# Layer-0 update and layer 1 as one stage, in a two-layer transformer kernel on eight cores

## The diff under test

`pe_upd`, `act_upd`, `dve_upd`, `pool_upd`, `sp_upd` and `pe_ln1`, `act_ln1`, `dve_ln1` go. Layer 1 now does the update itself, four token tiles for each chunk: chunk 0 ahead of its W1, chunk ci+1 within chunk ci, in two pairs of tiles that stand between W1 groups. The statistics are taken by tokens (`bn_stats`), and the normalized values are turned. Wo and W2 give tokens on the partitions (the activations are the stationary operand, the weights move), so residual, gate and output need no turn; the output is written in 128x512 pieces. K, V and R alternate group by group with part of W1 behind them. The weight stream has 12 buffers, of which 11 are filled while experts still run, and carries `wo` too. A core of the diff (waits and small helpers are cut):

```diff
-NPOOL = 6
+NPOOL = 12
...
-    g.dma_start(out=t.wo_sb[:], in_=aps["wo"]).then_inc(s["wo"], 16)
...
+        if NT - 19 <= j < NT - 19 + N_EARLY:
+            sp_weight(sp, t, s, dram, j - (NT - 19))
+        if NT - 5 <= j < NT - 1:
+            it = j - (NT - 5)
+            sp.dma_start(out=t.x1[0][:, it, :], in_=xtok[it]).then_inc(s["l1c"], 16)
...
+def split(ci):
+    return (16, 24) if ci == 0 else (8, 20)
...
+def pe_update(te, t, s, ci, pair):
...
+    w = [weight(te, t, s, "wo", ci, 8 * pair + ic)[:]... for ic in range(8)]
+    for it in (2 * pair, 2 * pair + 1):
...
+        for hf in range(2):
+            ps = t.pb[4 * (it % 2) + hf]
+            for ic in range(8):
+                last = te.matmul(ps, t.atile[:, ic, ks(it)], w[ic][:, half(hf)],
+                                 start=(ic == 0), stop=(ic == 7))
...
+def pe_turned(te, t, s, ci):
+    for it in range(4):
+        te.wait_ge(s["a_xb"], 4 * ci + it + 1)
...
+        for kc in range(8):
+            last = te.transpose(ps[:, ks(kc)], t.xn_bf[:, it, ks(kc)], t.eye_bf[:])
...
+    te.wait_ge(s["v_xt"], 4 * ci + 4)
     for kc in range(8):
...
+        for it in range(4):
+            last = te.transpose(t.pb[BANK_T[kc]][:, ks(it)], t.xt_tok[:, it, ks(kc)], t.eye[:])
...
+def pe_kvr(te, t, s, ci):
+    te.wait_ge(s["v_mx"], 8 * ci + 8)
+    for oc in range(8):
+        for kind, src, b, sem, free, old in (
+                ("wk", t.mixk, 2, "p_k", "v_sk", 4), ("wv", t.mixv, 4, "p_v1", "v_sv", 6),
+                ("wr", t.mixr, 6, "p_r", "a_sg", 8)):
...
+def pe_out(te, t, s, ci):
...
+        for kc in range(8):
+            last = te.matmul(t.pb[4 + hf], t.rkv[:, kc, ks(it)], w[kc][:, half(hf)],
+                             start=(kc == 0), stop=(kc == 7))
...
+    for hf in range(2):
...
+        for k in range(16):
+            w2 = weight(te, t, s, "w2", ci, 16 * hf + k)[:]...
+            for i in range(2):
+                ic = 2 * k + i
+                for it in range(4):
+                    last = te.matmul(t.pb[4 * hf + it], t.h1[:, ic, ks(it)], w2[:, half(i)],
+                                     start=(ic == 0), stop=(ic == 31))
...
 def pe_l1(te, t, s):
-    wait_upd(te, s)
-    pe_ln1(te, t, s, 0)
+    pe_update(te, t, s, 0, 0)
+    pe_update(te, t, s, 0, 1)
+    pe_turned(te, t, s, 0)
     for ci in range(NTC):
+        a, b = split(ci)
+        more = ci + 1 < NTC
+        pe_w1(te, t, s, ci, 0, a)
+        pe_kvr(te, t, s, ci)
+        if more:
+            pe_update(te, t, s, ci + 1, 0)
+        pe_w1(te, t, s, ci, a, b)
+        if more:
+            pe_update(te, t, s, ci + 1, 1)
+        pe_w1(te, t, s, ci, b, 32)
+        if more:
+            pe_turned(te, t, s, ci + 1)
+        pe_out(te, t, s, ci)
...
 def dve_l1(v, t, s):
...
     for ci in range(NTC):
         if ci + 1 < NTC:
+            dve_combine(v, t, s, ci + 1, 0)
+            dve_combine(v, t, s, ci + 1, 1)
+        dve_kvr(v, t, s, ci)
+        if ci + 1 < NTC:
+            dve_update(v, t, s, ci + 1, 0)
+            dve_update(v, t, s, ci + 1, 1)
+            dve_combine(v, t, s, ci + 1, 2)
+            dve_combine(v, t, s, ci + 1, 3)
+            dve_update(v, t, s, ci + 1, 2)
+            dve_update(v, t, s, ci + 1, 3)
+            dve_norm(v, t, s, ci + 1)
+            dve_mixes(v, t, s, ci + 1)
+        dve_out(v, t, s, ci)
...
+def pool_l1(g, t, s, xtok, out, dram):
+    wait_experts(g, s)
+    for m in range(4):
+        for k in range(2):
+            gather_y(g, t, s, dram, m, k)
+        load_sh(g, t, s, dram, m)
     for ci in range(NTC):
         if ci + 1 < NTC:
+            g.wait_ge(s["p_uo"], 8 * (ci + 1))
+            g.dma_start(out=t.atile[:], in_=dram["aout"][:, :, qs(ci + 1)]).then_inc(s["at"], 16)
+            if ci >= 1:
+                g.wait_ge(s["out"], 128 * ci)
+            for it in range(4):
+                m = 4 * (ci + 1) + it
+                g.dma_start(out=t.x1[(ci + 1) % 2][:, it, :], in_=xtok[m]).then_inc(s["xu"], 16)
+            for it in range(4):
+                m = 4 * (ci + 1) + it
+                for k in range(2):
+                    gather_y(g, t, s, dram, m, k)
+                load_sh(g, t, s, dram, m)
+        for n in range(8):
+            it, hf = n % 4, n // 4
+            g.wait_ge(s["v_o"], 8 * ci + n + 1)
+            g.dma_start(out=out[4 * ci + it][:, half(hf)],
+                        in_=t.x1[ci % 2][:, it, half(hf)]).then_inc(s["out"], 16)
```

More of the change, by code:

```diff
@@ L219, in alloc_routing, with alloc_small @@
     t.wbase = sb(nc, lay, "wbase", [128, NST], F32)
+def alloc_small(nc, lay, t):
+    t.l1vecs = sb(nc, lay, "l1vecs", [128, 7, 8], F32)
+    t.b1 = sb(nc, lay, "b1", [128, 32], F32)
+    t.decay = sb(nc, lay, "decay", [128, 8], F32)
+    t.first = sb(nc, lay, "first", [128, 8], F32)
+    t.carry_s = sb(nc, lay, "carry_s", [128, 8], F32)
+    t.carry_x = [sb(nc, lay, f"carry_x{i}", [128, 8], F32) for i in range(2)]
+    t.st1 = [sb(nc, lay, f"st1{i}", [128, 2, 6], F32) for i in range(2)]
+    t.mv1 = [sb(nc, lay, f"mv1{i}", [128, 4, 2], F32) for i in range(2)]
+    t.rs1, t.nmr, t.rr1, t.ln1, t.ln2, t.v2, t.rs2 = [
+        [sb(nc, lay, f"{n}{i}", [128, 4], F32) for i in range(2)]
+        for n in ("rs1", "nmr", "rr1", "ln1", "ln2", "v2", "rs2")]
+    t.small_end = lay.mark()
@@ new lines, in alloc_l1 @@
+def alloc_l1(nc, lay, t, early_at):
+    rp = region(lay, t.rows_at)
+    t.pool = [sb(nc, rp, f"pool{i}", [128, 8, 128], BF16) for i in range(N_EARLY)]
+    assert rp.mark() <= t.base
+    re = region(lay, early_at)
+    t.x1 = [sb(nc, re, "x1a", [128, 4, 1024], F32)]
+    t.atile = sb(nc, re, "atile", [128, 8, QG], BF16)
+    t.early_end = re.mark()
+    rs = region(lay, t.small_end)
+    t.ya, t.yb, t.sh = [[sb(nc, rs, f"{n}{i}", [128, 1024], F32) for i in range(2)]
+                        for n in ("ya", "yb", "sh")]
+    gx_at = rs.mark()
+    t.xn_bf = sb(nc, rs, "xn_bf", [128, 4, 1024], BF16)
+    t.g = [sb(nc, region(lay, gx_at + 2048 * i), f"g{i}", [128, 512], F32) for i in range(4)]
+    assert rs.mark() <= early_at
+    r = region(lay, t.early_end)
+    for i in range(N_EARLY, NPOOL):
+        t.pool.append(sb(nc, r, f"pool{i}", [128, 8, 128], BF16))
+    t.x1.append(sb(nc, r, "x1b", [128, 4, 1024], F32))
+    t.xnb = sb(nc, r, "xnb", [128, 8, TC], BF16)
+    xt_at = r.mark()
+    t.xt_tok = sb(nc, r, "xt_tok", [128, 4, 1024], F32)
+    t.s1 = sb(nc, region(lay, xt_at), "s1", [128, 4, 1024], F32)
+    t.xtk = [sb(nc, r, f"xtk{i}", [128, TC + 1], F32) for i in range(4)]
+    t.dif = [sb(nc, r, f"dif{i}", [128, TC], F32) for i in range(3)]
+    t.mixk, t.mixv, t.mixr, t.rkv = [sb(nc, r, n, [128, 8, TC], BF16)
+                                     for n in ("mixk", "mixv", "mixr", "rkv")]
+    t.b2 = sb(nc, r, "b2", [128, 1024], F32)
+    h_at = r.mark()
+    t.h1 = sb(nc, r, "h1", [128, 32, TC], BF16)
+    rt = region(lay, h_at + H_FREE * TC * 2)
+    t.S, t.sk = [[sb(nc, rt, f"{n}{i}", [128, TC], F32) for i in range(2)] for n in ("S", "sk")]
+    t.R = [sb(nc, rt, f"R{i}", [128, TC], F32) for i in range(2)]
+    assert rt.mark() <= r.mark()
@@ L313, in alloc_all @@
[L313 to L359, removed]
@@ L364 @@
+    alloc_l1(nc, lay, t, re.mark())
+    rc = region(lay, t.early_end)
+    n0 = (t.w_at - rc.pos) // 4096
+    t.ykeep = [sb(nc, rc if i < n0 else rw, f"ykeep{i}", [128, 1024], F32) for i in range(NKEEP)]
+    assert rc.pos <= t.w_at
 L0_INPUTS = ["xtok", "wkv", "wq", "wo", "kdec", "vdec", "qdec", "krope", "krope_p",
@@ L1306, in pool_first_weights @@
         gather_dn(g, t, s, dram, 0, c, top)
+WLIST = (("wo", 8), ("w1", 32), ("wk", 8), ("wv", 8), ("wr", 8), ("wo1", 8), ("w2", 32))
+N_WL = 104
+WAT = {"wo": 0, "w1": 8, "wk": 40, "wv": 48, "wr": 56, "wo1": 64, "w2": 72}
 def wsrc(aps, i):
[L1310 removed]
+    for name, n in WLIST:
         if i < n:
@@ L1373, in wait_experts @@
     e.wait_ge(s["p_d"], N_STEP)
[L1376 to L1399, removed]
@@ new lines, in split, with weight_stream @@
+def split(ci):
+    return (16, 24) if ci == 0 else (8, 20)
+def weight_stream():
+    out = [("wo", 0, k) for k in range(16)]
+    for ci in range(NTC):
+        a, b = split(ci)
+        out += [("w1", ci, k) for k in range(a)]
+        out += [(kind, ci, k) for k in range(8) for kind in ("wk", "wv", "wr")]
+        if ci + 1 < NTC:
+            out += [("wo", ci + 1, k) for k in range(8)]
+        out += [("w1", ci, k) for k in range(a, b)]
+        if ci + 1 < NTC:
+            out += [("wo", ci + 1, k) for k in range(8, 16)]
+        out += [("w1", ci, k) for k in range(b, 32)]
+        out += [("wo1", ci, k) for k in range(8)]
+        out += [("w2", ci, k) for k in range(32)]
+    return out
@@ new lines, with weight_used, sp_weight @@
+STREAM = weight_stream()
+PLACE = {w: n for n, w in enumerate(STREAM)}
+DONE = {"w1": ("p_w1", 32), "wk": ("p_k", 8), "wv": ("p_v1", 8), "wr": ("p_r", 8), "w2": ("p_w2", 32)}
+def weight_used(e, s, n):
+    kind, ci, k = STREAM[n]
+    if kind == "wo":
```

(289 more changed lines are left out.)

506 lines of the change are left out of this document (110 added, 396 removed).

## The program it belongs to

```python
def reference(x, ...):
    xn = layernorm(x)
    s = L0_attn(xn)                       # ... @ W_o
    g = silu(L0_ffn(xn))                  # prob0*y[slot0] + prob1*y[slot1] + shared
    x = x + s * g                         # "the update"
    xn = layernorm(x)
    # layer 1, attention part
    xt = layernorm(xn) * ln_w + ln_b
    x_prev = shift_by_one_token(xt)
    K = (xt*mk + x_prev*(1-mk)) @ Wk.T
    V = (xt*mv + x_prev*(1-mv)) @ Wv.T
    R = sigmoid((xt*mr + x_prev*(1-mr)) @ Wr.T)
    S[t] = S[t-1]*decay + K[t]            # scan over tokens
    s = xn + (R * (S*first + K) * V) @ Wo.T
    # layer 1, FFN part
    g = silu(relu(xn @ W1 + b1) @ W2 + b2)
    return x + s * g
```

## Where the time went without the edit

| what | before |
|---|---|
| median of 3 runs | 3500.55 us (3500.06 to 3637.39) |
| profiled execution, its own time | 3534.49 us |
| span of its slowest core (core 5) | 3532.9 us |
| granted TensorE clock, mean of that core | 0.892 |
| TensorE busy / VectorE busy | 2713.4 us (77%) / 1292.3 us (37%) |
| last expert matmuls to first W1 matmuls | 2345.87 to 2596.26 us |
| TensorE busy in 2600 to 2700 us / clock | 95.19 us / 0.98 |
| TensorE busy in 2700 to 2850 us / clock | 108.01 of 150 us / 0.85 |
| TensorE busy in 2550 to 2600 us / clock | 16.98 of 50 us / 0.57 |

### One profiled run, no edit

The page is one execution under the profiler, slowest core; times in us unless marked ns, Lnnn a source line. Parts: engine busy times, 40 slices in busy tenths (PEclk is TensorE's granted clock), DMA queues, the critical chain, the costliest instruction groups (busy, mean ns, idle before and its releaser), DMA issues.

```text
span 3532.9 us, 38859 instructions; the slowest of 8 cores (3506.9 to 3532.9 us)
## 1 busy us (share of the span) xinstructions
PE 2713.4 (77%) x12596; PEld 1241.7 (35%) x12596; DVE 1292.3 (37%) x1849; ACT 778.6 (22%) x1117; POOL 653.4 (18%) x808
## 2 busy tenths in 40 slices
PE   6798679888886778779887767875377786896877
PEld 6443234333332333334443323332233332332333
DVE  3311113588885212212221211224345425436151
ACT  1111000267665111111111111112131122121210
POOL 0041002222222333323333323322100000000000
PEclk9998889999988899989998888988688897997988
DMA  7989974577869888975678878756533352552533
GB/s 187 187 200 138 128 127 90 78 117 115 118 113 164 154 179 160 184 193 159 152 188 209 205 169 192 196 155 222 179 90 108 96 173 66 159 151 72 141 104 119
DMA packets 190929, 524.51 MB, mean 148 GB/s; under 512 B 54929, under 2 KB 63634, under 8 KB 173330
## 3 DMA queue, kind: packets, MB, share of 16 engines
q0 software_dynamic: 80560, 290.10, 45.0%
q1 hardware_dynamic: 110178, 231.94, 22.0%
HBM read 978.74 MB, written 202.11 MB: 334 GB/s over the span
## 4 chain that ended last, share of the span: by engine, by line
PE 49%; DMA 26%; DVE 12%; issue 6%; ACT 4%; POOL 2%; SPq 1%; another core or an unknown queue 0%; DVEq 0%; ACTq 0%; POOLq 0%
PE ps L1639 11%; PE ps L1690 6%; DMA xs<-x_slots 6%; DMA gu_sb<-wgu_bf,widx 6%; PE ps L1164 5%; PE ps L1191 5%; PE ps L1177 5%; DMA dn_sb<-wdn_bf,widx 4%; DMA shared<-so 3%; ACT expT L1053 3%; DMA xt<-xtok 2%; PE ps L661 2%; DVE rc L1072 2%; PE ps L655 2%; PE ps L1039 2%
## 5 line engine op out<-in xcount | busy, mean ns | idle before, releaser
L1164 PE MATMUL ps<-gu_sb,xT 128*128 128x512 bf16 x1248 | 330.6, 413 | 120.2 <-DMA gu_sb<-wgu_bf,widx 119.0
L1191 PE MATMUL ps<-dn_sb,hT 128*128 128x512 bf16 x1248 | 315.9, 399 | 52.6 <-DMA dn_sb<-wdn_bf,widx 51.4
L1053 ACT ACTIVATE expT<-ps,neg 128x1024 bf16<-128x1024 f32 (+1 forms) x320 | 299.1, 985 | 153.5 <-PE ps L1022 150.0
L1177 PE MATMUL ps<-gu_sb,xT 128*128 128x512 bf16 x1248 | 304.2, 388 | 0.0
L1639 PE MATMUL ps<-xnb_c,pool 128*128 128x512 bf16 x1024 | 236.1, 394 | 52.5 <-ACT gt L1717 22.4
L1264 DVE TENSOR_TENSOR h<-bc_a,ps 128x512 bf16<-128x512 f32 x78 | 53.6, 687 | 597.3 <-PE ps L1177 597.3
L1276 POOL DMA_INDIRECT gu_sb<-wgu_bf,widx x156 | 156.1, 1001 | 547.3 <-PE ps L1177 505.1
L1164 PEld LDWEIGHTS ps<-gu_sb,xT 128*128 128x128 bf16 x1248 | 127.1, 104 | 300.0 <-issue 179.6
L1039 PE MATMUL ps<-expT,V 128*128 128x512 bf16 (+3 forms) x640 | 184.7, 372 | 61.8 <-DVE ao L1076 42.7
L1072 DVE RECIPROCAL rc<-ps 64x512 f32<-64x512 f32 x64 | 214.6, 3353 | 46.4 <-PE ps L1039 45.5
L1690 PE MATMUL ps<-h,pool 128*128 128x512 bf16 x1024 | 226.9, 385 | 5.3 <-DVE bc_c L1575 4.0
(11 more groups left out here) (242 smaller groups left out, 3428.0 us busy)
## 6 DMA issues: line engine op xcount, KB each, us to landing
pool<-wl SPq DMA_DIRECT2D x384, 256.0 KB, 2.6
wgu_bf<-wgu POOLq DMA_DIRECT2D x48, 1024.0 KB, 13.7
wdn_bf<-wdn POOLq DMA_DIRECT2D x24, 1024.0 KB, 14.1
xs<-x_slots SPq DMA_DIRECT2D x78, 256.0 KB, 6.6
y_slots<-y SPq DMA_DIRECT2D x39, 512.0 KB, 6.4
wgu_bf<-wgu POOLq DMA_DIRECT2D x32, 512.0 KB, 9.7
wl<-w POOLq DMA_DIRECT2D x64, 256.0 KB, 8.4
y_part<-y SPq DMA_DIRECT2D x23, 512.0 KB, 6.3
```

What stands on the lines that cost most here:

```text
L1053: a.activation(t.expT[g % NE][:, 0:w], t.sc[g % 2][:, 0:w], AF.Exp, bias=t.neg10[:], scale=SCALE).then_inc(s["s_ex"], 1)
L1164: last = te.matmul(t.pb[n % 2], t.xT[j % 2][:, kc, :], t.gu_sb[c][:, 0, kc, :], start=(kc == 0), stop=(kc == 7))
L1177: last = te.matmul(t.pb[2 + n % 2], t.xT[j % 2][:, kc, :], t.gu_sb[c][:, 1, kc, :], start=(kc == 0), stop=(kc == 7))
L1191: last = te.matmul(t.pb[6 + hf], t.hT[m % 2][:, mt, :], t.dn_sb[c][:, mt, hf * 512:(hf + 1) * 512], start=(c == 0 and mt == 0), stop=(c == ...
```

## On the chip

Faster: a run takes 6.4% less time than it did.

The changed kernel takes 3276 us (3276.03 and 3276.76) where the kernel before takes 3500 us (3500.06 and 3500.55 beside the profiled 3534.49): a ratio of 0.936, 95% interval 0.932 to 0.940, so 224 us less.

A forecast was written before the change was run, and what follows sets the result against it. TensorE was taken as both the engine with most work and the one that waits. Terms: -153 - 135 - 50 + 62 + 75 = -201 us, perhaps 20 to 30 more from clock; likeliest 3280 us, between 3200 and 3350.

The forecast's parts named there:

- the stretch ahead of W1: Between last expert matmuls and first W1 matmuls: W1 waits for four token tiles instead of all 16, 153 us less.
- Layer 1's waits: TensorE's waits inside layer 1 for the recurrence, V copies, gate and layernorm rows should go: 135 us less.
- What the moved update costs: Inside layer 1: 42 us for 192 output projection matmuls of 12 tiles, some 20 us for turns of three chunks.
- new waits: At layer 1's chunk boundaries: VectorE waits for gathers before K, TensorE for the turn; 25 us each, 75 in all.
- the layernorm's row matmuls and small waits: Inside layer 1: the ones-row matmuls and small waits go as well, put at 40 us less.
- The clock: On TensorE: denser work may gain 20 to 30 us of clock, beyond the sum of the other terms.
- Tail: At the end of the program: a shorter tail, put at 10 us less.

## Review

### Why the prediction was right, and where its sizes were off

Forecast were 3280 us, from 3200 to 3350; measured, 3276 us, 224 less than the kernel before. The main cause of the gain is that layer 1 lost its own waits. With the update of chunks 1 to 3 left out of both kernels, so that nothing is moved, they still differ by 171 to 197 us, and in their traces TensorE's waits in layer 1 fall by 129 us, from 158 to 29. Moving that update off the serial stretch brought less: 27 to 53 us net by the runs, 73 by the traces.

That the forecast came within 4 us is partly luck. In the traces the stretch ahead of W1 and layer 1 each lost over 20 us more than was forecast, and the time of the slowest core differs by 258 us; the timed difference is 224 because the profiled execution of the old kernel was itself 34 us above its timed ones.

**The stretch ahead of W1.** Forecast was 153 us less, from the time of the fourth token tile plus 30 us; the mean of the cores fell from 249.3 to 73.8 us, 175.5 less. Right in kind. On the slowest cores W1 came 73.5 us after the experts instead of the forecast 95: the last of the four tiles was added 55.9 us after the experts, where the old kernel turned it after 64.6 us (the activations are loaded during the experts, so TensorE's first products start 1.8 us after them instead of 13.4), and from there to W1 it took 17.6 us, not 30.

**Layer 1's waits.** Forecast was that the waits for the recurrence (69 us), the layernorm's row statistics (26 within layer 1), the gate (22) and the copies of V (18) go. All four went. All waits of TensorE in layer 1 fell from 172.6 to 75.6 us on the slowest cores, new ones counted. The largest went through another part of the change than the forecast named: it put W1 behind K, V, R first. With all of W1 ahead of K, V, R in the last chunk, TensorE waited 1.8 us there, against 17.3 us in the old kernel. That kernel ran the scan and three more passes over all eight groups on VectorE once V was complete, 25 us in a row; now each pass follows its group while TensorE makes the next. In the other chunks this was not tried.

**What the moved update costs.** Forecast were 42 us of products, 20 of turns (transposes on TensorE that put features on the partitions) and 75 of new waits. The traces have 44 and 21 us, and 82 us of waits in layer 1 in all (means of the cores), of which 29 remain without the update of chunks 1 to 3. Leaving that update out takes 92 us off the changed kernel. The largest new wait was the one named: VectorE takes the next chunk's weighted sums ahead of the recurrence and sits 26.9 us for gathers and loads that could not start before the last output had left. With the sums moved behind the recurrence the kernel took 3236 us, 40 less. Only the spread was another than 25 us at each boundary: the boundary from chunk 0 to chunk 1 has no such wait, and at each boundary the turn holds TensorE a few us.

**The term that was mis-sized** inside layer 1 is the layernorm's row matmuls and small waits, put at 40 us. In the old kernel's trace the row matmuls alone take 36 us, and the waits beside the four named ones another 36 (172.6 less 136.6 on the slowest core), 19 of them for weights. So layer 1 lost 88 us where the terms make about 65: waits 172.8 to 82.3 us in the mean of the cores, row matmuls or turns 35.9 to 20.7, the products that both kernels have 702 to 676, and 44 of moved products added.

The clock, forecast to give 20 to 30 us, gave these 26: the same 3072 products stand closer together. The granted clock of TensorE in layer 1 was 0.88 to 0.89 on the old kernel's slowest core, a mixture of its two levels, and 0.92 to 0.97 on the new one's. It was lower where waits were more: in the mean of the cores 0.895 with 173 us of waits in the old layer 1, 0.924 with 131 (the update put behind W1), 0.955 with 82 in the changed kernel, 0.982 with 40 (the sums put behind the recurrence). The Trainium skill, "TensorE: Matmul & The Clock Gate", section "HAM oscillation — how this bites in real kernels", tells of a kernel that waits for a DMA in every turn of its loop and falls back to half clock each time; the traces agree in that the clock is lower where waits are more. At full clock groups of eight 512-column matmuls start 1.727 us apart, 0.216 us each. The same page, section "Wait — 56ns, not 53.3ns?", gives 215.7 ns for this shape, and the trace agrees.

**The place within W1** matters: with both pairs of token tiles behind W1, the kernel took 3342 us, 66 more. About half was the chain that W1 no longer hid (31.5 us of waiting for normalized tiles), and some 24 us a longer wait for weights.

**Tail.** Forecast 10 us shorter, measured 9.4.

What stays open: the timed difference of 224 us can't be divided by places exactly, because the profiled execution of the kernel before was 34 us above its timed ones. And the clock was not the same on all cores of the two kernels without the update: the old one's layer 1 took 888 to 893 us on four cores, and 918 to 936 on the four that ran 139 to 141 us at a third level of the granted clock, 0.8125, with nearly the same waits for engines; the new one's took 720 us on six cores and 743 on the two that had that level for 159 us. The 129 us above are of the cores without it. What brings it about no run here shows.

### What to carry to other kernels

To price moved work, leave the same work out of both the old and the new kernel: the two prices (119 to 178 us in the old place, 92 to 105 in the new) say what the move brought, while a table by stage credited it with 175 us and hid that the larger gain lay elsewhere. When an engine's program takes the next block's work ahead of this block's recurrence, it also takes that block's DMA waits; 40 us went by putting two calls of VectorE, and the gate that ScalarE makes of them, behind it. A chain of passes over a whole block can be hidden by running it group by group while the next groups are made: 17 us of waiting became under 2 in the chunk where this was tried alone.

### What the runs showed of the hardware

Eight cores at once ran matmuls at close to full granted clock where TensorE was dense: in the changed kernel without the update of chunks 1 to 3 the clock over layer 1 was 0.98 to 0.99 on six cores, and on core 0 it was 0.99 with TensorE busy 192 of 200 us in each of two stretches. The same trace shows a third level of the clock beside full and half. Cores 0 and 1 both had 0.8125 for 159 us, from 2442 us on, some 20 us after the begin of layer 1; 512-column products started 0.263 us apart there, and 0.216 us at full clock. In other traces, too, two neighbours had it in about the same stretch: cores 2 and 3, and later cores 6 and 7, in the kernel before without the update, cores 2 and 3 with the sums behind the recurrence, cores 2 and 3 and later cores 0 and 1 with W1 ahead in the last chunk, 108 to 150 us on each core. The traces of the kernels before and after have none. What brings it about no run here explains:

```profile
2442.00:2577.00 135.00, 129.29 (x525) 57.21 (x533) 45.26 (x76) 46.57 (x76) 0.00 (x0) 0.81 0.34 104
2600.00:2800.00 200.00, 191.84 (x901) 90.35 (x917) 83.36 (x132) 61.11 (x100) 7.75 (x15) 0.99 0.55 162
2800.00:3000.00 200.00, 191.87 (x904) 90.56 (x921) 75.96 (x120) 57.60 (x95) 7.37 (x14) 0.99 0.55 166
```

These are stretches of core 0: start and end, us, busy us of TensorE's matmuls, its weight loads, VectorE, ScalarE and GpSimd, each with its count, then granted clock, DMA share and GB/s.

Where the clock was lost outside that level, TensorE waited more, as the four clocks of layer 1 above show.
